# Feed-forward of two batches as one 2x2 block product with seven partial products

**Trace summary.** The page is one execution under the profiler, slowest core; times in us unless marked ns, Lnnn a source line. Parts: engine busy times, 40 slices in busy tenths (PEclk is TensorE's granted clock), DMA queues, the critical chain, the costliest instruction groups (busy, mean ns, idle before and its releaser), DMA issues.

```text
span 1706.5 us, 33876 instructions
## 1 busy us (share of the span) xinstructions
PE 1670.8 (98%) x11140; PEld 1433.5 (84%) x11140; DVE 946.0 (55%) x1901; ACT 710.9 (42%) x2627; POOL 503.3 (29%) x408
## 2 busy tenths in 40 slices
PE   6899999999999999999999999999999999999999
PEld 5899999999999877777777777777668888888887
DVE  7554444444443466666666666666654444444442
ACT  4122222222222677777777777777621111111110
POOL 4231113111311455555555555555420000000000
PEclk9999999999999999999999999999999999999999
DMA  7755665566556865655555555556532222222221
GB/s 262 235 184 161 205 199 172 160 188 214 164 172 167 266 153 155 156 161 161 149 147 147 147 147 150 156 155 155 157 123 75 74 74 74 74 74 74 74 78 45
DMA packets 155492, 251.08 MB, mean 147 GB/s; under 512 B 18145, under 2 KB 106081, under 8 KB 155458
## 3 DMA queue, kind: packets, MB, share of 16 engines
q1 hardware_dynamic: 155458, 250.63, 50.2%
HBM read 170.86 MB, written 79.72 MB: 147 GB/s over the span
## 4 chain that ended last, share of the span: by engine, by line
PE 94%; DVE 3%; DMA 2%; ACT 1%; issue 0%; SPq 0%; POOL 0%; ACTq 0%; DVEq 0%
PE bank L585 30%; PE bank L644 21%; PE bank L707 21%; PE bank L609 7%; PE bank L598 6%; PE bank L625 4%; PE bank L691 2%; PE bank L678 2%; PE bank L714 1%; PE bank L713 1%; DMA queries<-q_ring_lo 1%; DVE wide_lo L893 0%; ACT probs L812 0%; DMA raw_x<-in_x_t 0%; DMA cT_raw<-in_ctx 0%
## 5 line engine op out<-in xcount | busy, mean ns | idle before, releaser
L812 ACT ACTIVATE probs<-bank,neg_max 128x128 f32<-128x128 f32 x1024 | 362.8, 367 | 190.5 <-DVE neg_max L1041 190.3
L1277 POOL TENSOR_TENSOR probs<-probs,inv_sum 128x512 f32<-128x512 f32 x256 | 266.5, 1041 | 354.6 <-DVE inv_sum L1047 354.6
L585 PE MATMUL bank<-xT_hi,wide_hi 128*128 128x256 f32 x1024 | 293.0, 286 | 7.9 <-DVE q_ring_lo L933 4.3
L585 PE MATMUL bank<-xT_hi,wide_lo 128*128 128x256 f32 x1024 | 291.5, 285 | 0.0
L585 PE MATMUL bank<-xT_lo,wide_hi 128*128 128x256 f32 x1024 | 291.4, 285 | 0.0
L1038 DVE TENSOR_REDUCE row_max<-bank 128x4 f32<-128x512 f32 x256 | 175.7, 686 | 94.4 <-PE bank L598 94.4
L812 ACT ACTIVATION_READ_ACCUMULATOR probs<-bank,neg_max 128x1 f32 x1024 | 208.0, 203 | 0.0
L585 PEld LDWEIGHTS bank<-xT_hi,wide_hi 128*128 128x128 f32 x1024 | 198.3, 194 | 8.7 <-DVE q_ring_lo L933 4.5
L789 ACT ACTIVATE q_ring_hi<-bank,bq_col 128x256 fp32r<-128x256 f32 x128 | 60.6, 475 | 331.9 <-PE bank L585 323.2
L585 PEld LDWEIGHTS bank<-xT_hi,wide_lo 128*128 128x128 f32 x1024 | 198.4, 194 | 0.0
L585 PEld LDWEIGHTS bank<-xT_lo,wide_hi 128*128 128x128 f32 x1024 | 198.3, 194 | 0.0
(11 more groups left out here) (129 smaller groups left out, 3607.7 us busy)
## 6 DMA issues: line engine op xcount, KB each, us to landing
q_stack<-queries SPq DMA_DIRECT2D x96, 512.0 KB, 6.9
cT_raw<-in_ctx SPq DMA_DIRECT2D x32, 512.0 KB, 6.4
x_nat<-in_x SPq DMA_DIRECT2D x32, 512.0 KB, 6.6
raw_x<-in_x_t SPq DMA_DIRECT2D x32, 512.0 KB, 6.9
queries<-q_ring_hi SPq DMA_DIRECT2D x64, 256.0 KB, 2.6
queries<-q_ring_lo SPq DMA_DIRECT2D x64, 256.0 KB, 2.7
raw_x<-in_x SPq DMA_DIRECT2D x32, 512.0 KB, 8.6
attended<-x_out SPq DMA_DIRECT2D x32, 512.0 KB, 8.0
```

What stands on the lines that cost most here:

```text
L585: mm = nc.tensor.matmul(out, weights, data, start=(r == 0), stop=(r == GROUP_MM - 1))
L812: ins = nc.scalar.activation(m.probs[s % 4][:, j, :], m.score_ps[s % 2][:, j * P:(j + 1) * P], ACT.Exp, bias=m.neg_max[:, s, j:j + 1], sca ...
L1277: nc.gpsimd.tensor_tensor(m.probs[s % 4][:, :, :], m.probs[s % 4][:, :, :], m.inv_sum[:, s, :].unsqueeze(2).broadcast_to([P, GROUPS, P]), ...
```

**Starting point.**

- time, median of 3: 1704.89 us (1703.9 to 1706.28)
- profiled execution: its time, its span: 1708.32 us, 1706.5 us
- busy over the span: PE, PEld, DVE, ACT, POOL: 98%, 84%, 55%, 42%, 29%
- chain that ended last: PE, DVE, DMA, ACT: 94%, 3%, 2%, 1%
- of it the feed-forward's matmuls, line 707: 21%
- granted TensorE clock over the execution: 0.993 of full speed
- DMA rate: mean over the span, highest of 40 slices: 147 GB/s, 262 GB/s

**Computes.**

```python
def _L0_ffn_ref(x, weight, bias, lora_A, lora_B, lora_start_indices):
    y = jnp.einsum('bsd,od->bso', x, weight) + bias          # weight 1024 x 1024
    ...
    A = lora_A[adapter_idx]                                   # one adapter per batch, rank 16, of 3
    Bw = lora_B[adapter_idx]
    lo = jnp.einsum('bsr,bor->bso', jnp.einsum('bsd,brd->bsr', x, A), Bw) * LORA_SCALE
    return y + jnp.where(use_lora, lo, 0)

x = x + jnp.tanh(g_xattn[0]) * _L0_xattn_ref(_layernorm(x), ctx, ctx, Wq, bq, Wk, bk, Wv, bv, Wo, bo)
x = x + jnp.tanh(g_ffn[0]) * _L0_ffn_ref(_layernorm(x), weight, bias, lora_A, lora_B, starts)
```

**Change tried.** Two batches (256 rows) now form a 2x2 block product with the weight: rows in two blocks (one a batch), the inner dimension in two halves, the columns in two halves. Instead of eight block products seven are made (the Winograd form): three on blocks of the rows as they are, four on sums of blocks. The weight's four sums are made by VectorE in steps 1 and 30 of the attention and stored to DRAM, and seven weight operands (three blocks and four sums, 1 MB each) are loaded and split at the end of the attention and in the first turn of the feed-forward. For each pair GpSimd makes four sums of the transposed rows, ScalarE and VectorE split them, ScalarE copies three products out of PSUM, VectorE joins one, and GpSimd adds the parts to the rows in eight additions of 128x512. The LoRA branch's products are as many as before.

```diff
+A11, S1, A12, S4, S3, S2, A22 = PRODUCTS = range(7)
+PRODUCT_BANK = (0, 1, 0, 1, 2, 3, 2)
+SECOND = (A12, S4, A22)
+BLOCK_BANK = (0, 1, 2, 4)
+
+SUMS = (S1, S2, S4, S3)
+ON_TURN = (A11, A12, A22)
+
+ADDITIONS = ((0, 0, None), (1, 1, None), (3, 1, None), (2, 2, None), (3, 2, 2), (1, 3, 1), (2, 3, 3), (3, 3, 4))
+PRODUCT_MM = KC // 2 * TERMS
...
+        self.w_op, self.w_full = [], []
+        for o, at in zip(PRODUCTS, (92, 156, 108, 172, 124, 140, 60)):
+            self.w_op.append([home(f"w_op{o}_{t}", [P, KC // 2, HALF], F32R, (at + 8 * i) * KB)
+                              for i, t in enumerate(("hi", "lo"))])
+            self.w_full.append(home(f"w_full{o}", [P, KC // 2, HALF], F32, (at + 8) * KB))
+        self.w_block = {block: home(f"w_block{block[0]}{block[1]}", [P, KC // 2, HALF], F32, at * KB)
+                        for block, at in (((0, 1), 92), ((0, 0), 100), ((1, 1), 108), ((1, 0), 116))}
+        self.a_op, self.a_full = [], []
+        for o, at in zip(PRODUCTS, (0, 76, 4, 84, 196, 80, 192)):
+            self.a_op.append([home(f"a_op{o}_{t}", [P, KC // 2, P], F32R, (at + 2 * i) * KB)
+                              for i, t in enumerate(("hi", "lo"))])
+            self.a_full.append(home(f"a_full{o}", [P, KC // 2, P], F32, (at + 2) * KB))
...
-        self.f_ps, self.u_ps = bank[0:2], [bank[4], bank[7]]
+        self.f_ps, self.u_ps = [bank[0], bank[7], bank[5], bank[1], bank[6]], bank[4]
...
+WF_ORDER = (A11, A12, S1, S4, S3, S2, A22)
+WF_SUMS = (S3, S1, S2, A22)
+WF_BLOCK = {A11: (0, 0), A12: (1, 0), S4: (1, 1)}
+SUM_HOME = {S3: (1, 1), S1: (0, 1), S2: (0, 0), A22: (1, 0)}
...
+    def load_blocks():
+        sp.wait_ge(g.projected, ALL_GROUPS)
+        for k, n in ((1, 1), (0, 1), (0, 0), (1, 0)):
+            sp.dma_start(m.w_block[k, n][:, :, :],
+                         wf_v[:, 4 * k:4 * k + 4, n * HALF:(n + 1) * HALF]).then_inc(g.block_loaded, DMA)
+
+    def store_sums(first, last):
+        for n in range(first, last):
+            sp.wait_ge(g.wf_sum, 2 * n + 2)
+            o = WF_SUMS[n]
+            sp.dma_start(m.w_sums[o], m.w_block[SUM_HOME[o]][:, :, :]).then_inc(g.wf_sum_stored, DMA)
+
+    def load_wf(o):
+        for h in range(2):
+            if o in WF_SUMS:
+                src = m.w_sums[o][:, 2 * h:2 * h + 2, :]
+            else:
+                k, n = WF_BLOCK[o][0] * KC // 2 + 2 * h, WF_BLOCK[o][1] * HALF
+                src = wf_v[:, k:k + 2, n:n + HALF]
+            sp.dma_start(wf_piece(m, o, h)[2], src).then_inc(g.wf_loaded[2 * o + h], DMA)
...
+            load_blocks()
             sp.dma_start(m.la[:, :, :], args["lora_a_t"].rearrange("(k p) r -> p k r", p=P)).then_inc(g.la_loaded, DMA)
         if a.at(BATCHES - 2):
             sp.wait_ge(g.lb_zeroed, 1)
             for rows, src in ((slice(0, LR), args["lora_b_t"]), (slice(LR, LR + 1), args["bias"].unsqueeze(0)),
                               (slice(LO_ROW, STACK), args["lora_b_t"])):
                 sp.dma_start(m.lb_raw[rows, :], src).then_inc(g.lb_loaded, DMA)
-            load_wf(0)
+            store_sums(0, 4)
         if a.at(BATCHES - 1):
-            load_x1(Step(0))
-            sp.wait_ge(g.scored, BATCHES * UNITS)
-            load_x1(Step(1))
-            load_wf(1)
+            sp.wait_ge(g.wf_sum_stored, 4 * DMA)
+            load_wf(A11)
+            load_wf(A12)
+            load_x1(Step(0), 0)
+            load_wf(S1)
+            load_x1(Step(0), 1)
+            load_wf(S4)
         if a.at(BATCHES):
-            load_x1(Step(2))
+            sp.wait_ge(g.o_done, BATCHES * 2 - 1)
+            load_wf(S3)
+            load_wf(S2)
+            sp.wait_ge(g.o_done, BATCHES * 2)
+            load_wf(A22)
...
+    def lora_down(i, b):
+        if not i.within(PAIRS):
+            return
+        if i.at(0) and b == 0:
             pe.wait_ge(g.la_loaded, DMA)
             pe.wait_ge(g.at_lo, 2 * BATCHES)
-        need(pe, g.x2_full, b.n * 2 + 2)
-        need(pe, g.u_lo, b.n)
+        need(pe, g.x2_full, i.n * 4 + 2 * b + 2)
+        need(pe, g.u_lo, i.n * 2)
         for k in range(KC):
             row = LO_ROW * (k % 2)
-            mm = nc.tensor.matmul(m.u_ps[k % 2][row:row + LR, 0:P], m.la[:, k, :], m.x2_full[b.slot(2)][:, k, :],
+            mm = nc.tensor.matmul(m.u_ps[row:row + LR, b * P:(b + 1) * P], m.la[:, k, :], m.x2_full[b][:, k, :],
                                   start=(k < 2), stop=(k >= KC - 2))
         mm.then_inc(g.u_done, 1)
 
-    def feed(b, h):
-        if not b.within(BATCHES):
-            return
-        if b.at(0):
-            pe.wait_ge(g.exp_done, BATCHES * UNITS)
-        need(pe, g.x2_lo, b.n * 2 + 2)
-        need(pe, g.out_ready, b.n * 2 + h - 1)
-        x2T = m.x2T[b.slot(2)]
-        for r in range(GROUP_MM):
+    def product(i, o):
+        if not i.within(PAIRS):
+            return
+        ps = m.f_ps[PRODUCT_BANK[o]]
+        if o in (A11, A12, A22):
+            need(pe, g.a_lo, i.n * 3 + ON_TURN.index(o) + 1)
+        else:
+            need(pe, g.s_lo, i.n * 4 + SUMS.index(o) + 1)
+        if o == A11:
+            if i.at(0):
+                pe.wait_ge(g.exp_done, BATCHES * UNITS)
+            need(pe, g.out_ready, i.n * 4 - 3)
+        if o == S1:
+            need(pe, g.out_ready, i.n * 4 - 2)
+        if o == S3:
+            if i.at(0):
+                pe.wait_ge(g.x1_ready, BATCHES * 2)
+            need(pe, g.out_ready, i.n * 4 - 1)
+        if o == S2:
+            need(pe, g.u2_ready, i.n)
+        if o in SECOND:
+            need(pe, g.copied, i.n * 3 + SECOND.index(o) + 1)
+        for r in range(PRODUCT_MM):
             k, term = divmod(r, TERMS)
-            if b.at(0) and r % (2 * TERMS) == 0:
-                pe.wait_ge(*wf_low(g.wf_lo, 4 * h + k // 2))
-            nc.tensor.matmul(m.f_ps[h][:, :], x2T[term // 2][:, k, :], m.wfs[h][term % 2][:, k, :],
-                             start=(r == 0), stop=False)
-        if b.at(0):
+            if i.at(0) and r % (2 * TERMS) == 0:
+                pe.wait_ge(*wf_low(g.wf_lo, o, k // 2))
+            mm = nc.tensor.matmul(ps[:, :], m.a_op[o][term // 2][:, k, :], m.w_op[o][term % 2][:, k, :],
+                                  start=(r == 0), stop=(r == PRODUCT_MM - 1 and o not in SECOND))
+        mm.then_inc(g.product, 1)
+
+    def lora_up(i, q):
+
+        if not i.within(PAIRS):
+            return
+        b, h = divmod(q, 2)
+        ps = m.f_ps[BLOCK_BANK[q]]
+        if i.at(0) and q == 0:
             pe.wait_ge(g.lb_lo, 2)
-        need(pe, g.u_lo, b.n + 1)
+        need(pe, g.u_lo, i.n * 2 + b + 1)
+        if q == 3:
+            need(pe, g.out_ready, i.n * 4)
         cols = slice(h * HALF, (h + 1) * HALF)
-        nc.tensor.matmul(m.f_ps[h][:, :], m.uT[:, :], m.lb_hi[:, cols], start=False, stop=False)
-        nc.tensor.matmul(m.f_ps[h][:, :], m.uT[:, :], m.lb_lo[:, cols], start=False,
+        nc.tensor.matmul(ps[:, :], m.uT[b][:, :], m.lb_hi[:, cols], start=(q == 3), stop=False)
+        nc.tensor.matmul(ps[:, :], m.uT[b][:, :], m.lb_lo[:, cols], start=False,
                          stop=True).then_inc(g.f_done, 1)
 
     def feed_forward(i):
-        lora_down(i)
-        feed(i, 0)
-        turn_x2(i + 1)
-        feed(i, 1)
+        product(i, A11)
+        lora_down(i, 0)
+        lora_down(i, 1)
+        product(i, S1)
+        product(i, A12)
+        lora_up(i, 0)
+        product(i, S4)
+        lora_up(i, 1)
+        turn_x2(i + 1, 0)
+        product(i, S3)
+        product(i, S2)
+        turn_x2(i + 1, 1)
+        product(i, A22)
+        lora_up(i, 2)
+        lora_up(i, 3)
...
+    def turned_x2(i, b):
+
+        if not i.within(PAIRS):
+            return
+        need(act, g.u_done, i.n * 2 - 1 + b)
+        need(act, g.s_full, i.n * 4)
         for f in range(2):
-            need(act, g.x2_turned, b.n * 2 + f + 1)
-            part = slice(4 * f, 4 * f + 4)
-            nc.scalar.activation(flat(m.x2T[b.slot(2)][0][:, part, :]), m.turn_ps[f][:, :], ACT.Copy).then_inc(g.x2_hi, 1)
-            nc.scalar.activation(flat(m.x2_full[b.slot(2)][:, part, :]), m.turn_ps[f][:, :],
+            need(act, g.x2_turned, i.n * 4 + 2 * b + f + 1)
+            nc.scalar.activation(rows_of(m.x2_full[b][:, 4 * f:4 * f + 4, :]), m.turn_ps[f][:, :],
                                  ACT.Copy).then_inc(g.x2_full, 1)
+            o = ((A11, A12), (None, A22))[b][f]
+            if o is not None and o != A22:
+                turned_high(i, o)
+
+    def turned_high(i, o):
+        if not i.within(PAIRS):
+            return
+        need(act, g.product, i.n * 7 - 7 + o + 1)
+        nc.scalar.activation(rows_of(m.a_op[o][0][:, :, :]), m.turn_ps[int(o != A11)][:, :], ACT.Copy).then_inc(g.a_hi, 1)
+
+    def sum_high(i, o):
+        if not i.within(PAIRS):
+            return
+        need(act, g.s_full, i.n * 4 + SUMS.index(o) + 1)
+        nc.scalar.activation(m.a_op[o][0][:, :, :], m.a_full[o][:, :, :], ACT.Copy).then_inc(g.s_hi, 1)
+
+    def copy_part(i, o):
+
```

(206 more changed lines are left out.)

284 lines of the change are left out of this document (141 added, 143 removed).

**Forecast.** TensorE was taken to bound the feed-forward: 1704.9 us less 43.5 saved over 16 pairs, plus 9.5 given back (first pair 6, weight's sums 2, end 1.5), gave 1670.9 us; predicted 1671, range 1661 to 1686.

**Effect.** Run time went up by 1.9%.

| | before | after |
|---|---|---|
| time, median | 1705.51 us (4 runs) | 1737.3 us (1735.21 to 1739.45, 4 runs) |
| ratio | | 1.0188, 95% interval 1.0174 to 1.0202 |
| profiled execution: time, span | 1708.32, 1706.5 us | 1735.21, 1733.4 us |
| busy PE, PEld, DVE, ACT, POOL | 98, 84, 55, 42, 29% | 95, 81, 62, 45, 45% |

The account below looks back on a forecast made before the run.

Parts of the forecast that it names:

- the matmuls and their price: Feed-forward on TensorE: 12 of 96 matmuls of 512 columns leave each pair, at 0.2265 us each, 2.72 us, giving 25.1 us.
- the other engines keep up: Steady feed-forward pairs: other engines fit into 25.1 us, operands come 1 to 2 us early, nearly all gain kept.
- the price of VectorE's operations: Feed-forward: VectorE's work goes from 13 to some 16 us a pair.
- the start: Attention steps with the weight's sums, before the feed-forward: 2 us given back.
- the first pair: First feed-forward pair: weight operands and next rows load together, VectorE stands at row statistics; an estimated 6 us given back.
- the end: After the last pair: a longer end, GpSimd's last additions ahead of the last output, 1.5 us given back.
- The forecast's case for slower: Feed-forward: GpSimd operations of 1.5 us or more; chain sets pairs 3 us above 27.8, about 1760 us; slower's chance 0.05.

**Why the prediction was wrong.**

**What set the time.** The change made the kernel 1.9% slower (1737.3 us against 1705.5). The main cause is that in the feed-forward a ring of VectorE and GpSimd working in turn takes 28.1 us a pair of batches, a little more than the 27.8 us that TensorE needed before the change. TensorE's shorter work, 24.8 us a pair, is therefore not on the path, and 14 x (28.33 - 24.76) = 50 us of gain are lost. Against the kernel before the pairs themselves are only 7 us longer; the rest of the 26.9 us between the profiled executions is 13.2 us before the feed-forward, for the sums of the weight, and 8.2 us in the first pair, less 1.5 us at the end. With the ring out of the way the kernel bore these and was still faster than before. The ring is 16.9 us of VectorE, from the output that an addition releases to the next variance, and 11.1 us of GpSimd, from that variance's power over six additions and two operand sums to the next release. When GpSimd's eight additions were cut to one column each, everything else kept, TensorE had no gap, a pair took 24.76 us and the kernel 1684.7 us. When only two of the additions were moved ahead of the power and the four low parts were given a first operand from PSUM (from a bank with other numbers, so this shows the time and not a result), with GpSimd still doing all of its work, it was 24.77 us and 1687.4 us.

**Right: the matmuls and their price.** The forecast took 12 matmuls of 0.2265 us from each pair, 2.72 us, down to 25.1 us. They still start 0.2265 us apart after, and with the ring out of the way a pair is 24.8 us, 0.3 us less than forecast.

**Wrong, and decisive: the other engines keep up.** The forecast followed the chain from the end of the sixth product, S2, through VectorE's join of that product, GpSimd's additions and sums and VectorE's low parts, and found every operand 1 to 2 us early. It names nothing that stands in GpSimd's queue ahead of the addition that the join releases. In GpSimd's order four other additions do, behind the power for the second batch's normalization, which waits for the variance. So after the power at 1468.6 us GpSimd began, at 1469.1 us, five additions in a row, 6.74 us, of which two had had their parts ready since 1457 us while it stood idle for 4.75 us. Moving those two ahead, the same work in another order, brought the pair from 28.33 to 26.58 us and the kernel from 1737.3 to 1712.95 us. The forecast compared the busy sums of the engines with 25.1 us; these fitted (GpSimd 61% and VectorE 69% busy between 1400 and 1600 us), and the ring did not.

**Wrong: the price of VectorE's operations.** The forecast gave VectorE some 16 us a pair by its rows of before, where GpSimd made nothing but a power. It was busy for 69% of 28.3 us, which is 19.6 us. Beside a working GpSimd, the low part of a sum (both operands in SBUF, 128x512) took 1313 ns against 675 ns for one with an operand in PSUM, and the normalization of a row (128x1024) 1725 ns against 812 in the kernel before. With the first operand taken from PSUM the low part took 686 ns, the pair fell to 26.26 us and the kernel to 1710.7 us. The Trainium skill, page "SBUF — State Buffer", section "SBUF: two separate sides", says that VectorE and GpSimd share a pair of SBUF ports as an exclusive lock for the whole instruction, among others for a VectorE operation with two SBUF inputs against a GpSimd operation that reads SBUF. The trace agrees in that both sides fell together when the operand moved, GpSimd's from 1729 to 1294 ns.

**Under-sized: the start, 2 us forecast, 13.2 measured.** The weight's sums were taken for a little VectorE work. In step 1 VectorE, whose queue is in order, waited 13.8 us for 4 MB of blocks to land and TensorE stood 12.3 us behind it; soon after, the kernel was 12.5 us behind the kernel before, of the 13.2 us at the feed-forward's first matmul. With neither the sums nor their loads and stores, the kernel took 1722.8 us, 14.5 us less, and was 2.0 us ahead of the kernel before at that place. The loads alone have a price as well: with no sum in step 1 but the 4 MB still loaded there, it was 5.9 us behind, as GpSimd waited 6.0 us for the next batch's rows and TensorE 5.2 us behind GpSimd. That kernel, with all sums in step 30, gained nothing (1738.4 us): eight sums of 1.79 us are 14.3 us of VectorE in a step of some 20 us in which it had 13.6 us of other work. Four sums there, as in the changed kernel, show no cost of their own.

**Under-sized: the first pair.** Forecast were 25.1 + 6 us, measured 36.0. The largest single wait there is 2.96 us for GpSimd's low part of the weight. No run took this piece by itself, so its causes stay open. With the ring mended the pair still took 34.6 to 35.2 us.

**Right: the end.** The last pair with the tail was forecast 1.2 us shorter (2.7 saved, 1.5 given back) and is 1.5 us shorter.

By stretches, measured against forecast in the profiled executions: pairs 14 x (28.33 - 25.1) = 45 us, start 11 us, first pair 5 us, end 0: 61 us, which is the way from the forecast 1671 us to 1732 us, the 1704.9 us of before with the 26.9 us between the profiled executions. The forecast's case for slower had the right kind of mechanism, a chain through both engines that sets the pair, but put it at 30.8 us a pair and hung it on GpSimd operations of 1.5 us or more (the additions took 1.40 us in the mean, and the chain set the pair all the same), and slower was given a chance of only 0.05.

A kernel with right results, the faster order, low parts from PSUM and cheaper sums of the weight wasn't made. An estimate from the runs is 1687 less 13 for sums that cost nothing, about 1674 us; it would need the operand sums to be in PSUM by right, and what puts them there isn't priced here.

**What to carry to other kernels.**

When a change takes work from the engine that bounds a stage and gives it to others, busy sums that fit prove nothing. Write out for one period what each in-order queue holds between a wait and the release that another engine needs, and add up every ring; an operation whose input lies ready belongs ahead of the next wait, not behind it. Price the new helpers' operations as they run beside each other (VectorE and GpSimd on SBUF at once took up to twice as long here), and give a wait for a large load in a busy in-order queue as much care as a wait on the path, since it becomes one. Count the load itself too where the stage lives on loads of its own.

**What the runs showed of the hardware.**

- A single-source VectorE operation slows beside GpSimd as well: x_row (128x1024, SBUF to SBUF) took 1725 ns while GpSimd's additions ran, 812 ns in the kernel before, 813 ns with one-column additions, and with two additions moved ahead 1.68 us for the first batch's and 0.81 us for the second's, which then found GpSimd mostly idle. The Trainium skill, page "SBUF — State Buffer", section "SBUF: two separate sides", lists a VectorE operation in a two-port mode among those that take the lock; the slow-down agrees, though no trace shows the mode in which this one ran.
- GpSimd's 128x512 addition took 1.28 us by itself and 1.74 us where it met VectorE's two-SBUF-operand work.
- A VectorE operation with one operand in PSUM didn't slow beside GpSimd: the low parts from PSUM took 686 ns while GpSimd made its sums, and 675 to 683 ns elsewhere.
- After TensorE had stood 2.34 us the granted clock fell to 1.2 GHz for some 3 us, with matmuls 0.43 us apart. Between 1400 and 1650 us, the kernel with two additions moved ahead stood 1.5 us at the longest and the one with low parts from PSUM 1.0 us, and no stretch of 5 us there shows a clock under 1.00.
- A pair without a gap is 24.8 us and not the 25.1 that the count of large matmuls gives. The small matmuls of the two batches now stand in one run, so that TensorE changes shapes less often, which may be why; no run took it apart.
